# A shorter router, and row scatters ahead of LayerNorm 1's scale and bias on GpSimd

**Profile.** The page is one execution under the profiler, slowest core; times in us unless marked ns, Lnnn a source line. Parts: engine busy times, 40 slices in busy tenths (PEclk is TensorE's granted clock), DMA queues, the critical chain, the costliest instruction groups (busy, mean ns, idle before and its releaser), DMA issues.

```text
span 701.0 us, 16018 instructions
## 1 busy us (share of the span) xinstructions
PE 613.9 (88%) x3559; PEld 391.1 (56%) x3560; DVE 338.9 (48%) x1423; ACT 350.5 (50%) x802; POOL 402.2 (57%) x505
## 2 busy tenths in 40 slices
PE   3787787788788578999999999999999999999980
PEld 2443444344343145666676776767766667667750
DVE  4578878888888243111333343434343433434320
ACT  4687888888786222333343434344443434343430
POOL 6227777777766447750255555656555555556562
PEclk9999999999999669999999999999999999999995
DMA  4235655655665424542356555656556555554206
GB/s 126 88 105 195 228 181 192 233 198 187 210 215 188 166 90 169 180 158 87 65 97 105 98 102 91 106 95 104 95 95 102 97 96 96 101 97 85 54 17 120
DMA packets 67116, 89.66 MB, mean 128 GB/s; under 512 B 15120, under 2 KB 56208, under 8 KB 66832
## 3 DMA queue, kind: packets, MB, share of 16 engines
q0 software_dynamic: 24896, 35.70, 26.4%
q1 hardware_dynamic: 42192, 53.63, 24.6%
HBM read 49.25 MB, written 46.30 MB: 136 GB/s over the span
## 4 chain that ended last, share of the span: by engine, by line
PE 71%; DVE 11%; issue 7%; POOL 4%; ACT 3%; DMA 2%; DVEq 0%; POOLq 0%; ACTq 0%
PE ps L677 30%; PE ps L719 10%; PE ps L721 10%; PE ps L706 6%; PE ps L659 4%; DVE nm L989 3%; PE ps L857 2%; POOL slot_rows L412 2%; PE ps L651 2%; DMA slot_rows<-rowbuf,slot 2%; ACT pr_or_xT_sg L547 1%; PE ps L831 1%; PE ps L755 1%; PE ps L762 1%; PE ps L792 1%
## 5 line engine op out<-in xcount | busy, mean ns | idle before, releaser
L677 PE MATMUL ps<-wgu_s,pr_or_xT_sg 128*128 (+1 forms) x640 | 230.9, 484 | 0.2
L902 DVE TENSOR_TENSOR at_n2T_or_h<-pr_or_xT_sg,ps 128x176 f32<-128x176 f32 x160 | 54.1, 338 | 252.2 <-ACT pr_or_xT_sg L528 252.2
L483 POOL DMA_INDIRECT out<-qT_or_xg_yy,ixa x64 | 99.6, 1557 | 104.6 <-issue 61.7
L483 POOL DMA_INDIRECT acc<-qT_or_xg_yy,ixa x64 | 99.8, 1560 | 70.7 <-ACT qT_or_xg_yy L622 46.9
L677 PEld LDWEIGHTS ps<-wgu_s,pr_or_xT_sg 128*128 128x128 f32 x640 | 110.1, 192 | 51.6 <-issue 5.1
L412 POOL DMA_INDIRECT slot_rows<-rowbuf,slot x96 | 95.7, 997 | 41.6 <-issue 32.6
L622 ACT ACTIVATE qT_or_xg_yy<-ps,wj 128x256 f32<-128x256 f32 x128 | 60.7, 474 | 112.9 <-PE ps L721 112.9
L528 ACT ACTIVATE pr_or_xT_sg<-ps 128x176 f32<-128x176 f32 x160 | 50.9, 318 | 119.2 <-PE ps L677 119.2
L989 DVE TENSOR_REDUCE nm<-ps 128x4 f32<-128x512 f32 x128 | 87.3, 684 | 31.2 <-PE ps L755 30.2
L719 PE MATMUL ps<-wdn_s,n_rem_or_hT 128*128 (+1 forms) x320 | 95.6, 381 | 0.6 <-ACT n_rem_or_hT L630 0.6
L721 PE MATMUL ps<-wdn_s,n_rem_or_hT 128*128 (+1 forms) x320 | 95.2, 379 | 0.0
(11 more groups left out here) (150 smaller groups left out, 772.6 us busy)
## 6 DMA issues: line engine op xcount, KB each, us to landing
qT_or_xg_yy<-slot_rows SPq DMA_DIRECT2D x128, 146.0 KB, 2.5
wgu_s<-wgu SPq DMA_DIRECT2D x17, 704.0 KB, 4.4
wdn_s<-wdn SPq DMA_DIRECT2D x34, 256.0 KB, 5.6
xq<-x SPq DMA_DIRECT2D x16, 128.0 KB, 4.6
xr<-x SPq DMA_DIRECT2D x16, 128.0 KB, 2.3
out<-x SPq DMA_DIRECT2D x16, 128.0 KB, 1.7
n_transposed<-at_n2T_or_h SPq DMA_DIRECT2D x16, 128.0 KB
pr_or_xT_sg<-n_transposed SPq DMA_DIRECT2D x16, 128.0 KB, 2.2
```

Source lines behind the costliest of these rows:

```text
L483: g.indirect_dma_start(acc_d[r % 2], bass.IndirectOffsetOnAxis(ap=ixa[:, r:r + 1], axis=0), yy[:, r % 4, :], None, bounds_check=T - 1, oob ...
L677: last = t.matmul(ps[:, GB + w, 0:GU], x[:, c * P:(c + 1) * P], wgu_s[:, bass.ds(e, 1), c, :].rearrange("p a f -> p (a f)"), start=(c == 0 ...
```

**Old kernel.**

- time, median of 3 runs: 706.08 us (705.56 to 713.95)
- time of the profiled execution: 702.77 us
- its span: 701.0 us
- TensorE busy in the span: 613.9 us (88%)
- GpSimd, ScalarE, VectorE busy: 402.2, 350.5, 338.9 us
- in 120 to 180 us: TensorE, VectorE, ScalarE, GpSimd busy of 60 us: 47.91, 51.60, 49.09, 45.53 us
- in 300 to 500 us: the same of 200 us: 199.91, 67.84, 78.94, 98.28 us
- mean granted clock of TensorE in 240 to 300 us, in 300 to 660 us: 0.82, 1.00

**Reference program.**

```python
x = x + xattn(layernorm(x), ctx, ctx)
x = x + ffn(layernorm(x))

def ffn(x2d):
    scores = softmax(x2d @ wg_router.T)
    topk_w, topk_idx = top_k(scores, 6)
    topk_w = topk_w / (sum(topk_w) + 1e-20)
    pos_in_e = number of earlier (token, choice) pairs of the same expert
    valid = pos_in_e < C                       # C = 2 * (2048 * 6 // 32) = 768
    xe[e, pos_in_e] = x2d row, where valid
    ye = (silu(xe @ w_gate) * (xe @ w_up)) @ w_down
    y = sum over the 6 choices of ye[e, pos_in_e] * topk_w, where valid
    return y + (silu(x2d @ ws_gate) * (x2d @ ws_up)) @ ws_down
```

**Change tried.** Each expert's region in the table becomes 17 blocks of 128 rows (it was 7), so that every possible pair has a row of its own, and no pair is sent elsewhere. The running count of rows per expert starts at the region's first block instead of at zero, and the count product on TensorE (a sum over 128 partitions) then gives the slot itself; the reduction over the experts writes it as a whole number. The position's comparison with the capacity, the three operations that followed, and the two counters that were stepped go. The top 6 are picked from the exponentials, not from the normalized scores, and the weights are the exponentials over the sum of the six (plus 1e-20 times the sum of all). GpSimd copies the token's number into the row, from a table made at the start. In the expert stage the masking of the token's number goes. GpSimd's list has the scatters ahead of LayerNorm 1's scale and bias. Declarations of tiles and semaphores are cut here.

```diff
@@ -49,11 +49,9 @@
 NE2 = NEXP + NSHARED
 SH_TILES = NSHARED * B
 MOE_TILES = (T * TOPK) // P + NEXP
-REG_BLOCKS = CAP_BLOCKS + 1
+REG_BLOCKS = T // P + 1
 REGION = REG_BLOCKS * P
-BLOCKS = NEXP * REG_BLOCKS
-TRASH = BLOCKS * P
-IDLE_BLOCK = BLOCKS + TOPK * T // P
+IDLE_BLOCK = NEXP * REG_BLOCKS
 ALL_BLOCKS = IDLE_BLOCK + 1
 XROW = 320
 WCOL, ICOL = D, D + NEXP
...
@@ -342,6 +330,7 @@
                 if not isinstance(i, int) or i >= 4:
                     sp.wait_ge(sig["x_tr"], i - 3)
                     sp.wait_ge(sig["wj_ready"], i - 3)
+                    sp.wait_ge(sig["ixa_ready"], i - 3)
                 block_at = nc.values_load(btab[0:1, bass.ds(i, 1)], engines=(mybir.EngineType.SP,), min_val=0,
                                           max_val=IDLE_BLOCK, skip_runtime_bounds_check_because="a minimum with the last block")
                 sp.dma_start(xg[:, r % 4, :], xe_d[bass.ds(block_at, 1), :, 0:XCOLS].rearrange("a p c -> p (a c)")
@@ -385,8 +374,8 @@
             g.iota(lane[:, :], [[1, NEXP]], base=0, channel_multiplier=0, allow_small_or_imprecise_dtypes=True)
             g.iota(jcol[:, :], [[1, 1]], base=0, channel_multiplier=1, allow_small_or_imprecise_dtypes=True)
             g.iota(thr[:, :], [[P, CAP_BLOCKS]], base=0, channel_multiplier=0, allow_small_or_imprecise_dtypes=True)
-            g.iota(tok[:, :], [[1, 1]], base=0, channel_multiplier=1, allow_small_or_imprecise_dtypes=True)
-            g.iota(trc[:, :], [[T, TOPK]], base=TRASH, channel_multiplier=1, allow_small_or_imprecise_dtypes=True)
+            g.iota(tok[:, :], [[P, B]], base=0, channel_multiplier=1)
+            g.iota(run[:, 0, :], [[REG_BLOCKS, NEXP]], base=0, channel_multiplier=0, allow_small_or_imprecise_dtypes=True)
             g.memset(neghalf[:, :], -0.5)
             g.memset(vx[:, :, :, DH:DH + 1], 1.0).then_inc(cp, 1)
 
@@ -405,8 +394,11 @@
             def scatter(c, u):
 
                 pool.wait_ge(sig["slot_ready"], c + 1)
-                pool.wait_ge(sig["ids_ready"], c + 1)
+                pool.wait_ge(sig["w_ready"], c + 1)
                 pool.wait_ge(sig["n2_ready"], c + 1)
+                settle(pool)
+                g.tensor_copy(rbi[:, u, ICOL:ICOL + 1], tok[:, bass.ds(c, 1)]).then_inc(sig["id_ready"], 1)
+                pool.wait_ge(sig["id_ready"], c + 1)
                 settle(pool)
                 for k in range(TOPK):
                     g.indirect_dma_start(xe_d.rearrange("b p c -> (b p) c"),
@@ -457,6 +449,8 @@
                     settle(pool)
                     g.tensor_copy(vx[:, o, :, 0:DH], cb[:, o, :].rearrange("p (k d) -> p k d", d=DH)
                                   ).then_inc(sig["vx_ready"], 1)
+                if has(b, -2):
+                    scatter(b - 2, u)
                 if has(b, 3):
                     pool.wait_ge(sig["mean1"], b + 4)
                     if due(b + 3):
@@ -465,8 +459,6 @@
                 if isinstance(b, int) and b == -2:
                     selector()
 
-                if has(b, -2):
-                    scatter(b - 2, u)
 
             steps(pool, step)
 
@@ -870,8 +862,7 @@
             v.memset(qs[:, :, :], 0.0)
             v.memset(ks[:, :, :], 0.0)
             v.memset(mm[:, :, :], 0.0)
-            v.memset(rb[:, :, :], 0.0)
-            v.memset(run[:, 0, :], 0.0).then_inc(sig["const_dve"], 1)
+            v.memset(rb[:, :, :], 0.0).then_inc(sig["const_dve"], 1)
 
             def x_copy(i, m, r):
                 w = r % 2
@@ -881,17 +872,14 @@
 
             def take_rows(i, m, r):
 
-                v.tensor_scalar(idm[:, r % 2:r % 2 + 1], xg[:, r % 4, ICOL:ICOL + 1].bitcast(U32), T - 1, None,
-                                ALU.bitwise_and).then_inc(sig["idm_ready"], 1)
                 e = nc.values_load(etab[0:1, bass.ds(i, 1)], engines=(mybir.EngineType.DVE,), min_val=0, max_val=NEXP - 1,
                                    skip_runtime_bounds_check_because="a sum of 31 comparisons")
                 if not isinstance(i, int) or i >= 4:
                     dve.wait_ge(sig["y_ready"], i - 3 + B)
                 v.tensor_copy(wj[:, r % 4:r % 4 + 1], xg[:, r % 4, bass.ds(WCOL + e, 1)]).then_inc(sig["wj_ready"], 1)
-                dve.wait_ge(sig["idm_ready"], i + 1)
                 if not isinstance(i, int) or i >= 8:
                     dve.wait_ge(y_st[r % 4], 32 * m + 16 * (r // 4) - 16)
-                v.tensor_tensor(ixa[:, r:r + 1], idm[:, r % 2:r % 2 + 1], gone[:, bass.ds(i, 1)],
+                v.tensor_tensor(ixa[:, r:r + 1], xg[:, r % 4, ICOL:ICOL + 1].bitcast(U32), gone[:, bass.ds(i, 1)],
                                 ALU.bitwise_or).then_inc(sig["ixa_ready"], 1)
 
             def gated(i, m, r, shared):
@@ -907,12 +895,12 @@
                 gt = oh[:, :, :].rearrange("p k e -> p (k e)").rearrange("p (e k) -> p e k", k=CAP_BLOCKS)
                 if i == 2:
                     dve.wait_ge(sig["cnt"], 1)
-                    v.tensor_scalar(cc[:, :], ps[:, LB, 0:NEXP], float(CAP), None, ALU.min).then_inc(sig["cc_ready"], 1)
+                    v.tensor_scalar(fill, ps[:, LB, 0:NEXP], jcol[:, :], None, ALU.add).then_inc(sig["fill_ready"], 1)
+                    v.scalar_tensor_tensor(csl, lane[:, :], -float(REGION), ps[:, LB, 0:NEXP], ALU.mult,
+                                           ALU.add).then_inc(sig["bas_ready"], 1)
+                    dve.wait_ge(sig["bas_ready"], 1)
+                    v.tensor_scalar(cc[:, :], csl, float(CAP), None, ALU.min).then_inc(sig["cc_ready"], 1)
                     dve.wait_ge(sig["cc_ready"], 1)
-                    v.scalar_tensor_tensor(fl0, lane[:, :], float(REGION), cc[:, :], ALU.mult,
-                                           ALU.add).then_inc(sig["fl0_ready"], 1)
-                    dve.wait_ge(sig["fl0_ready"], 1)
-                    v.tensor_scalar(fill, fl0, jcol[:, :], None, ALU.add).then_inc(sig["fill_ready"], 1)
                     v.tensor_tensor(gt, cc[:, :].unsqueeze(2).broadcast_to([P, NEXP, CAP_BLOCKS]),
                                     thr[:, :].unsqueeze(1).broadcast_to([P, NEXP, CAP_BLOCKS]),
                                     ALU.is_gt).then_inc(sig["gt_ready"], 1)
@@ -1015,13 +1003,11 @@
 
                     c = b - 2
                     dve.wait_ge(sig["tix_ready"], c + 1)
-                    v.tensor_copy(ixf[:, :, 0], tix[:, 0:TOPK]).then_inc(sig["ixf_ready"], 1)
                     v.tensor_reduce(s6[:, :], top[:, 0:TOPK], X, ALU.add).then_inc(sig["s6_ready"], 1)
-                    dve.wait_ge(sig["ixf_ready"], c + 1)
                     v.tensor_tensor(oh[:, :, :], lane[:, :].unsqueeze(1).broadcast_to([P, TOPK, NEXP]),
-                                    ixf[:, :, :].broadcast_to([P, TOPK, NEXP]), ALU.is_equal).then_inc(sig["oh_ready"], 1)
+                                    tix[:, 0:TOPK].unsqueeze(2).broadcast_to([P, TOPK, NEXP]), ALU.is_equal).then_inc(sig["oh_ready"], 1)
                     dve.wait_ge(sig["s6_ready"], c + 1)
-                    v.tensor_scalar(s6e[:, :], s6[:, :], 1e-20, None, ALU.add).then_inc(sig["s6e_ready"], 1)
+                    v.scalar_tensor_tensor(s6e[:, :], zs[:, :], 1e-20, s6[:, :], ALU.mult, ALU.add).then_inc(sig["s6e_ready"], 1)
                 if has(b, -1):
 
                     dve.wait_ge(xr_in[o], 16 * (h + u))
@@ -1047,7 +1033,7 @@
                     dve.wait_ge(sig["r6_ready"], c + 1)
                     if due(16 * TOPK * h):
                         dve.wait_ge(pair_st[u], 16 * TOPK * (h - 1))
-                    v.tensor_scalar(rb[:, u, WCOL:WCOL + NEXP], sc[:, :], r6[:, :], None,
+                    v.tensor_scalar(rb[:, u, WCOL:WCOL + NEXP], pe_[:, :], r6[:, :], None,
                                     ALU.mult).then_inc(sig["w_ready"], 1)
                 if has(b, -1):
 
@@ -1058,10 +1044,6 @@
                 if has(b, -1):
                     dve.wait_ge(sig["x2_ready"], b)
                     v.bn_stats(st2[:, :], x2[:, :]).then_inc(sig["stat2"], 1)
-                if has(b, -2):
-                    if due(c):
-                        dve.wait_ge(sig["tok_ready"], c)
-                    v.tensor_copy(rbi[:, u, ICOL:ICOL + 1], tok[:, :]).then_inc(sig["ids_ready"], 1)
                 if has(b, -1):
                     dve.wait_ge(sig["stat2"], b)
                     if due(b - 1):
@@ -1085,13 +1067,10 @@
                 rowmax(4)
                 if has(b, -2):
                     dve.wait_ge(sig["pp_ready"], c + 1)
-                    v.tensor_reduce(pk[:, :], pp[:, :, :], X, ALU.add).then_inc(sig["pk_ready"], 1)
-                    dve.wait_ge(sig["ids_ready"], c + 1)
-                    v.tensor_scalar(tok[:, :], tok[:, :], float(P), None, ALU.add).then_inc(sig["tok_ready"], 1)
-                    dve.wait_ge(sig["pk_ready"], c + 1)
-                    v.tensor_scalar(va[:, :], pk[:, :], float(CAP), None, ALU.is_lt).then_inc(sig["va_ready"], 1)
```

(40 more changed lines are left out.)

**Effect.** Run time went up by 1.1%.

| | before | after |
|---|---|---|
| time, median of 10 runs each | 708.77 us (705.56 to 717.09) | 717.72 us (715.70 to 719.01) |
| ratio after / before, 95% interval | | 1.0112 [1.0074, 1.0151] |
| time of the profiled execution; span | 702.77; 701.0 us | 716.88; 715.0 us |
| start of the last of 16 LayerNorm 1 | 201.68 us | 219.27 us |
| from there to the end | 499.3 us | 495.7 us |

The change makes the kernel 1.1% slower, less than the 2% from which a result counts as slower. The ratio is worked out from the fast runs alone (those within 1.5% of the fastest of their kernel), so it isn't the quotient of the two medians. The profiled execution of before was shorter than each of its timed ones, so the two traces differ by 14 us and the medians by 9. The traces lose 17.6 us up to the last LayerNorm 1 and win 3.6 back behind it.

The account below looks back on a forecast made before the run. GpSimd's new order makes LayerNorm 1's bias late, so attention steps hang on 30.6 us through two, less 1.2 and 0.9, halved to 14.25: +7 us over 14 steps, less 1 to 2 from the shorter drain; 711 us, range 702 to 721.

Parts of the forecast that it names:

- GpSimd's added copy: Attention stage, GpSimd: copying the token number adds an estimated 0.45 us per step, semaphore included.
- The bias: LayerNorm 1's bias on GpSimd, after 8.8 us of scatters: ready near 136.4, some 3 us too late for ScalarE.
- The round through two steps: Attention stage: LayerNorm 1 to next LayerNorm 2 scale 16.6, value copy 3.74, scatters 8.8, scale and bias 1.5: 30.6 us.
- slack behind ScalarE: Attention stage: about 1.2 us of slack behind ScalarE, taken off the 30.6 us for two steps.
- VectorE's dropped operations: Attention stage, VectorE: about nine small operations per batch go, taking 0.9 us per step off its path.
- The cut: Attention stage: 1.2 us behind ScalarE and 0.9 on VectorE, 2.1 us in all, come off the 30.6 us.
- The stretch from LayerNorm 1 to the next step's LayerNorm 2 scale: Attention stage, part of the 30.6 us: 16.6 us before, to shrink to 14.5.
- GpSimd's part: Rest of the 30.6 us: to the value copy's end 3.74, scatters 8.8, scale and bias 1.5; 14.04 us.
- the 14.25 forecast: Attention stage: each step takes 14.25 us, 0.5 more than now, which is +7 us over 14 steps.
- GpSimd's own round: Attention stage: GpSimd's work per step becomes 13.46 + 0.45 = 13.9 us.
- The expert stage: Stage where TensorE is busy throughout: stays as it was, no change in time.
- the case that GpSimd's gaps shrink: Attention stage, GpSimd: its gaps shrink and the shorter router wins, near 700 us; no separate chance given.

**Why the prediction was right in range and direction, and short in size.**

The main cause of the 1.1% is the order in GpSimd's list: LayerNorm 1's scale and bias come behind six scatters, ScalarE gets the bias 2.43 us too late in every second step, TensorE pauses 2.73 us behind it and runs on at half its clock for some 6 us, and the steps hang on a round of 30.6 us through two of them. Two kernels that differ in that order alone, both with the shortened router and with the weight load moved to the step's end, took 697.6 us (old order) and 718.7 us (new order). The measured difference to before is smaller, 9 us, because that kernel in the old order lies 11 us below the kernel before. How these 11 us divide between the shortened router and the later load isn't shown: the kernel before was not run with the later load.

- GpSimd's added copy was estimated at 0.45 us: right. From the copy's start to the first scatter's it is 0.19 + 0.83 = 1.02 us, where the first scatter used to follow after 0.58. With the copy given back to VectorE the changed kernel took 712.9 and not 717.7 us.
- The bias was forecast to come some 3 us too late: right in kind, 2.43 us, and only in every second step, since in the other one GpSimd idles 3.48 us for LayerNorm 2's mean.
- The round through two steps was summed to 30.6 us and then cut by 2.1 us: 1.2 of slack behind ScalarE and 0.9 for VectorE's dropped operations. The cut is the step that failed. The round measured 30.63 us (127.62 to 158.25), steps 15.3 us and not 14.25. The stretch from LayerNorm 1 to the next step's LayerNorm 2 scale, 16.6 us before, was to shrink to 14.5; it measured 17.02 us (127.62 to 144.64). That the sum without the cut met the round to 0.03 us is luck: the rest of the round, GpSimd's part, measured 13.61 us and not 14.04. Most of that is the copy and six scatters, 8.44 us and not 8.8: the idle time counted in for the scatters held 4.0 us of waiting for slots over 14 steps.
- What stood in place of the cut: behind its pause TensorE ran at half its clock, a term that the prediction doesn't have. A group of eight value matmuls (the attention's weights times the values) took 1.94 us there, against 1.06 for the next such group, at a clock of 1.00. VectorE's saving did come: it had the queries ready for their transposes 5.49 us after LayerNorm 1 (132.68 + 0.43 against 127.62), and 6.53 before (125.65 + 0.41 against 119.53). (By the diff eleven of its operations went, not the nine that were counted.) But TensorE, which before took them up 0.13 us later, came to them after 1.14 us, so the transposes began 6.63 us after LayerNorm 1, against 6.66 before:

```profile
125.65 0.41 DVE L1112 TENSOR_TENSOR qs<-n_rem_or_hT,qs 128x256 bf16<-128x256 f32 x1
...
126.19 0.62 PE L651 MATMUL ps<-idb,qs 128*128 128x128 bf16 x8 [0.73 <-DVE qs L1112]
```

- What the clock took can be read from one place. With matmuls added to fill TensorE's pause, the changed kernel took 713.9 us, 3.8 less, as they shifted the pattern and hit the pause in some steps only. Where they hit it (LayerNorm 1 at 98.53, 2.58 us late) the clock stayed at 1.00, the transposes began 5.11 us after LayerNorm 1, and the stretch to the next LayerNorm 2 scale took 15.00 us. So with the clock whole 1.6 of the 2.1 us come off, and 15.00 + 13.61 us would make steps of about 14.3, near the 14.25 forecast. This is an estimate from one stretch: of the 1.6 us that a step lost against before (15.26 to 13.69), some 0.6 would be the round's and 1.0 the clock's.
- In steady steps of the old order the shorter VectorE list gained nothing: with the shortened router and the load at the step's end, ten steps averaged 13.67 us, against 13.69 before. GpSimd's own round had been put at 13.9 us there, a little too long. That kernel won its time behind the last LayerNorm 1, 492.1 us to the end against 499.3. The changed kernel gave back 3.6 us there, where 1 to 2 were forecast.
- The prediction took for granted that the shortened router by itself does no harm. With GpSimd's old order and the load in its old place it took 729.6 us. GpSimd's longer list pushes the last scatter up to the weight load's issue, and the row buffer, which ScalarE needs, comes free late:

| kernel | load issued after the last scatter's start | buffer written again after it |
|---|---|---|
| before | 0.96 us | 3.16 us |
| shortened router, old order | 0.13 us | 5.14 us |
| shortened router, LayerNorm 1 between the fourth and fifth scatter | -0.43 us | 5.72 us |
| shortened router, old order, load at the step's end | 6.35 us | 2.95 us |

The new order starts the scatters before LayerNorm 1, so in the changed kernel the load comes 2.58 us after the last one (125.07, 127.65), and ScalarE no longer waits for the buffer at all. It trades a wait that, with the fall of the clock in its steps (0.88 over 60 to 200 us), costs some 20 us for one that costs less: that is why the whole is better than either half. The order alone, put into the kernel before, took 734.7 us, as the long router's slots come so late that every step waits for the bias.

- The expert stage stayed as forecast: TensorE is busy 159.94 of the 160 us from 500 to 660. And a time near 700 us, forecast for the case that GpSimd's gaps shrink, came with the old order and the load moved: 697.6 us.

The Trainium skill's page "Trainium Kernel Development and Optimization", under Key Constraints, has DMAs issued from the SP, ACT and POOL queues run on the same 16 DMA engines and interleave. The trace agrees: with the shortened router in the old order, while the buffer was waited for (129.8 to 135.2 us), the queue with the load had 78.5% of the engines' time and the scatters' queue 19.1%.

**What to carry to other kernels.**

An engine's list that is full has no free place: what is moved ahead in it makes something else late by as much, so find each waiting engine's slack (5.6 us here, against 8.4 us moved in front) and follow the round until it closes, over two steps if need be. Don't take a saving off such a round before asking what the wait in it does to TensorE: after a pause of 2.73 us the clock fell, and the slower matmuls ate the saving. And look at which transfers start right behind a release that others wait for: with the shortened router in the old order, a bulk load moved by some us was worth 32 us (729.6 to 697.6), more than the whole change; in the new order, where nobody waits for that release, it was worth nothing (717.7 and 718.7 us).

**What the runs showed of the hardware.**

In the changed kernel TensorE's granted clock fell to half, from 2.4 to 1.2 GHz, again and again in the attention stage, where in the kernel before it was whole (1.00) from 60 to 200 us. After the pause of 2.73 us that ended at 128.76 it was at half until about 135. Windows of the changed kernel, 126 to 136 and 146 to 148 us (us, then busy times of PE, PEld, DVE, ACT and POOL, the granted clock, DMA share and GB/s):

```profile
126.00:128.00 2.00, 0.03 (x1) 0.00 (x0) 1.82 (x6) 0.38 (x1) 1.33 (x5) 1.00 0.43 148
...
130.00:132.00 2.00, 2.00 (x14) 0.59 (x14) 2.00 (x6) 1.38 (x3) 1.30 (x6) 0.50 0.99 391
132.00:134.00 2.00, 2.00 (x14) 0.58 (x8) 0.97 (x3) 0.77 (x3) 1.40 (x2) 0.50 0.54 185
134.00:136.00 2.00, 2.00 (x18) 1.43 (x17) 0.42 (x2) 1.89 (x4) 1.62 (x2) 0.65 0.41 146
...
146.00:148.00 2.00, 2.00 (x14) 0.35 (x7) 1.97 (x7) 1.23 (x3) 1.83 (x8) 0.50 0.88 339
```

It fell again in the slice from 144 to 146 us (0.91 there), in the step without the long wait, where TensorE had only gaps of 0.49 and 0.52 us ahead of it, and gaps of 0.57 and 0.60 us in the kernel before didn't bring it down. With only the table widened in the kernel before, gaps of 0.58 and 0.60 us stood ahead of a fall to 0.50 that lasted until 84 us, and the step took 18.51 us where 13.7 is usual, without a late bias and with a wait of 0.17 us for the row buffer. No run settles why. The Trainium skill's page "TensorE: Matmul & The Clock Gate", section "Wait — 56ns, not 53.3ns?", gives the two levels, 1.2 and 2.4 GHz. The trace has both: in the changed kernel eight value matmuls took 1.94 us at 130.94, where the granted clock was 0.50, and 1.06 us at 138.46, where it was 1.00, somewhat under twice as long.

A transfer's landing isn't a fixed time: the row buffer under six scatters of 128 rows each was free 2.95 us after the last one's start with the load issued 6.35 us behind it, and 5.72 us after with the load issued 0.43 us ahead of it.
